# Negated maxima and transposed scores in two parts of two row groups each

## The edit

The two parts are g = 0 (row groups 0 and 1) and g = 1 (row groups 2 and 3). `minus_max`, `scores_t` and `aux` are each called once per part. The first `minus_max` needs the maxima of its two row groups and those of the image rows; it stands between two `weighted` calls. The first `exps` waits for the first part of the transposed scores, the third for the second part, and the fifth for the image keys. ScalarE's second `aux` stands behind the first `exps`.

```diff
-            def minus_max(n, u):
+            def minus_max(n, u, g):
-                pe.wait_ge(dv_S, n * 3 + 3)
-                mm(bank[REST][:, 0:TXT], mmax[u], negid16[:], start=True, stop=True)
-                for c in range(4):
+                pe.wait_ge(dv_S, n * 3 + (2 + g))
+                mm(bank[REST][64 * g:64 * g + 64, 0:TXT], mmax[u][:, 2 * g:2 * g + 2, :], negid16[:], start=True, stop=True)
+                for c in (2 * g, 2 * g + 1):
                     r = slice(32 * c, 32 * c + IMG)
                     last = mm(bank[REST][32 * c:32 * c + 32, TXT:S], mimg[u][r, :], negid16[r, 32 * c:32 * c + IMG], start=True, stop=True)
                 last.then_inc(pe_A, 1)
-            def scores_t(n, u, par):
-                wait_alone(pe, ac_aux, n + 1)
+            def scores_t(n, u, par, g):
+                wait_alone(pe, ac_aux, n * 2 + (g + 1))
                 for j in range(HJ):
                     for k in range(3):
-                        for c in range(4):
+                        for c in (2 * g, 2 * g + 1):
...
                 weighted(n - 1, 0, 1)
+                minus_max(n, 1, 0)
                 weighted(n - 1, 0, 2)
-                minus_max(n, 1)
+                scores_t(n, 1, par, 0)
+                minus_max(n, 1, 1)
                 if not last_:
                     chunk(k + 1, 4)
-                scores_t(n, 1, par)
+                scores_t(n, 1, par, 1)
                 image_scores_t(n, 1, par)
...
                 weighted(n - 1, 1, 1)
+                minus_max(n, 0, 0)
                 weighted(n - 1, 1, 2)
-                minus_max(n, 0)
+                scores_t(n, 0, 1 - par, 0)
+                minus_max(n, 0, 1)
                 chunk(k + 2, 0)
-                scores_t(n, 0, 1 - par)
+                scores_t(n, 0, 1 - par, 1)
                 image_scores_t(n, 0, 1 - par)
...
-            def aux(n, u):
-                act.wait_ge(pe_A, n + 1)
-                actf(amax[u], bank[REST][:, 0:S], ACT.Copy).then_inc(ac_aux, 1)
+            def aux(n, u, g):
+                act.wait_ge(pe_A, n * 2 + (g + 1))
+                r = slice(64 * g, 64 * g + 64)
+                actf(amax[u][r, :], bank[REST][r, 0:S], ACT.Copy).then_inc(ac_aux, 1)
...
-                if c % 4 == 0:
-                    act.wait_ge(pe_ST, n * 2 + (c // 4 + 1))
+                if c % 2 == 0:
+                    act.wait_ge(pe_ST, n * 3 + (c // 2 + 1))
...
-                aux(n, 1)
+                aux(n, 1, 0)
                 exps(n, 1, 0)
+                aux(n, 1, 1)
                 exps(n, 1, 1)
...
-                    dve.wait_ge(pe_A, n - 1)
+                    dve.wait_ge(pe_A, n * 2 - 2)
```

More of the change, by code:

```diff
@@ L722, in _ @@
             image_scores(0, 0, 0)
+            minus_max(0, 0, 0)
+            scores_t(0, 0, 0, 0)
+            minus_max(0, 0, 1)
             chunk(1, 0)
-            minus_max(0, 0)
             values(0, 0)
-            scores_t(0, 0, 0)
+            scores_t(0, 0, 0, 1)
             chunk(1, 1)
@@ L1017, in _ @@
                     to_xt(IMAGES + 1)
-            aux(0, 0)
+            aux(0, 0, 0)
             exps(0, 0, 0)
+            aux(0, 0, 1)
             exps(0, 0, 1)
@@ L1066, in step @@
                 n = k * 2 + 2
-                aux(n, 0)
+                aux(n, 0, 0)
                 exps(n, 0, 0)
+                aux(n, 0, 1)
                 exps(n, 0, 1)
```

## What the kernel has to compute

```python
h = concat([tokens(x), txt], axis=1)        # 16 samples, 16 image + 128 text rows, 192 features
h = h + attention(layernorm(h))             # 12 heads of 16: softmax(q k^T / 4) v, then a projection
h = h + experts(layernorm(h))               # 8 experts (192 -> 768 -> 192, gelu), the best 2 per row
```

## Where the time went without the edit

| what | value |
|---|---|
| median of 3 runs | 414.3 us (414.21 to 414.99) |
| the profiled execution: time, span | 414.41 us, 412.4 us |
| busy over the span: PE, DVE, ACT, POOL | 84%, 65%, 49%, 53% |
| busy from 130 to 250 us (120 us of attention): PE, DVE, ACT, POOL | 101.93, 101.72, 65.65, 68.37 us |
| granted TensorE clock from 130 to 250 us | 1.00 |

### Profiler output for the unedited kernel

How to read it: one execution, slowest core, us unless ns; L and a number is a source line. 1 busy time by engine, 2 the same in 40 slices (tenths; PEclk the granted TensorE clock), 3 DMA queues, 4 the chain that set the end, 5 groups by cost and what they waited for, 6 DMA issues and landing times. The chain is left out here.

```text
span 412.4 us, 13450 instructions
## 1 busy us (share of the span) xinstructions
PE 348.3 (84%) x4716; PEld 281.2 (68%) x4716; DVE 268.1 (65%) x841; ACT 202.3 (49%) x438; POOL 218.1 (53%) x286
## 2 busy tenths in 40 slices
PE   0896579798888888888888789979999999999980
PEld 0795346465655565665666579769999999999860
DVE  3989545738898989888888795935445454545430
ACT  4435225655655565656562376643635445464320
POOL 4764203633465656656574277754655556545632
PEclk9999668969999999999999999999999999999995
DMA  8974101450414141414101313344544454334221
GB/s 239 256 179 108 64 2 27 115 150 3 135 62 137 58 134 58 134 58 134 58 0 60 101 49 120 137 99 69 75 73 67 63 79 70 53 48 49 31 30 19
DMA packets 29327, 35.07 MB, mean 85 GB/s; under 512 B 3602, under 2 KB 25539, under 8 KB 29283
## 3 DMA queue, kind: packets, MB, share of 16 engines
q1 hardware_dynamic: 20931, 26.32, 22.5%
q0 software_dynamic: 8352, 8.14, 13.3%
HBM read 22.54 MB, written 11.91 MB: 84 GB/s over the span
## 5 line engine op out<-in xcount | busy, mean ns | idle before, releaser
L821 PE MATMUL bank<-area,w1s 128*128 128x256 f16 (+1 forms) x750 | 83.5, 265 | 2.1 <-ACT area L1097 1.4
L1090 ACT ACTIVATE area<-bank 128x512 f16<-128x512 f32 (+1 forms) x75 | 42.3, 564 | 70.5 <-PE bank L821 67.0
L821 PEld LDWEIGHTS bank<-area,w1s 128*128 x750 | 69.0, 98 | 11.6 <-issue 2.7
L836 PE MATMUL bank<-w2s,area 128*128 x828 | 73.1, 246 | 0.7 <-DVE xt L1523 0.6
L836 PEld LDWEIGHTS bank<-w2s,area 128*128 128x128 f16 x828 | 66.4, 98 | 3.5 <-issue 1.0
L1505 DVE TENSOR_TENSOR area<-area 128x512 f16<-128x512 f32 (+1 forms) x75 | 46.2, 643 | 29.7 <-ACT area L1091 29.6
L1759 POOL DMA_INDIRECT routed_rows<-area x36 | 37.0, 1026 | 41.7 <-DVE area L1380 31.6
L1829 POOL DMA_INDIRECT out<-xt,area x25 | 40.3, 1613 | 33.8 <-DMA out<-xt,area 20.8
L1829 POOL DMA_INDIRECT out<-xt x21 | 34.0, 1619 | 30.3 <-DMA out<-xt 20.7
L567 PE MATMUL bank<-xt,wqk 128*128 (+1 forms) x255 | 42.7, 305 | 0.8 <-DVE xt L1227 0.8
L1091 ACT ACTIVATE area<-bank 128x512 f32<-128x512 f32 (+1 forms) x75 | 42.0, 560 | 0.0
(11 more groups left out here) (249 smaller groups left out, 653.9 us busy)
## 6 DMA issues: line engine op xcount, KB each, us to landing
stage<-a_w SPq DMA_DIRECT2D x16, 384.0 KB, 3.3
stage<-a_w SPq DMA_DIRECT2D x16, 192.0 KB, 3.2
area<-routed_rows SPq DMA_DIRECT2D x12, 196.0 KB, 2.5
w2s<-a_tok_w SPq DMA_DIRECT2D x3, 720.0 KB, 13.3
routed_rows<-area SPq DMA_DIRECT2D x9, 196.0 KB
xt<-routed_rows SPq DMA_DIRECT2D x9, 196.0 KB, 3.1
h<-a_txt SPq DMA_DIRECT2D x2, 768.0 KB, 14.5
area<-a_w SPq DMA_DIRECT2D x8, 192.0 KB, 3.3
```

The costliest lines, as they stand in the source:

```text
L821: last = mm(o, w, xe[q][:, t, 0:rows], start=n == 0, stop=n == 4)
L836: last = mm(bank[7][:, D * h:D * h + D], g[q][:, at:at + P], w, start=f == 0 and k == 0 and g is gh, stop=f == FC - 1 and k == 1)
L1090: actf(chunks_of(gh[q], b, rows), src, ACT.Gelu_apprx_tanh)
```

## Measured

The edit cost 0.72% of the run time.

The changed kernel took 416.61 us (median of 12 executions, 413.70 to 418.66), for 414.25 us (410.49 to 417.74) of the kernel before: ratio 1.0072, interval 1.0039 to 1.0104. So it is slower by 2 to 3 us, where 3 us less were forecast. Ratios and intervals are taken from the executions of each kernel that lie near its quickest one, so a ratio can differ from the quotient of two medians.

The account below looks back on a forecast made before the run. No engine is full in the attention stage; the chain between VectorE, ScalarE and TensorE sets the time. Eight pairs of samples at 0.4 us save about 3 us, giving 411.3 us, range 408.3 to 414.6.

Parts of the forecast that it names:

- the mechanism in the steady samples: Attention stage: first exponentials start some 0.7 us earlier, no longer waiting for the whole set of transposed scores.
- 0.1 for the odd and 0.3 for the even samples: Attention stage: of 0.7 us, 0.3 us reaches the even samples' halving and output projection, 0.1 us VectorE in odd ones.
- TensorE's added work: Transposed scores: 0.55 us more per sample, plus 0.2 to 0.4 us for second negation and tile-shape changes; about 0.9 us.
- the product of eight pairs and 0.4 us: Whole attention stage: eight pairs of samples at 0.4 us give about 3 us; the expert stage starts that much earlier.
- The two waits that were to take up the added work: TensorE's waits before the even samples' output projection (1.01 us) and the odd samples' values (1.21 us) absorb 0.9 us.
- The rival named in the prediction: TensorE's added work before values and next scores does not fit: 0.25 us in 16 samples, 418.3 us; chance of slower 0.17.

## Looking back

### Why the prediction was wrong

**The main cause.** What the change gains from sample 3 on (3.1 us) it loses in the attention stage's first samples. With the old form put back in samples 0 to 2 alone the kernel took 410.96 us, ratio 0.9892; with the new form in those samples alone 418.64 us, ratio 1.0118. The change doubles the time that TensorE needs for the transposed scores, and the first samples have no room for that: in parts of them TensorE runs at half clock (1.2 GHz), in sample 2 after it stood idle for 2.67 us before the change and 3.73 after it. From the first transposed scores of sample 2 to the next sample's scores it took 8.99 us instead of 7.37. With TensorE kept busy by spare matmuls ahead of that sample, in both kernels, the clock stayed at 2.4 GHz and the difference shrank from 1.62 to 0.54 us. The changed kernel with this filling ran in 410.23 us, for 414.17 of the kernel before, and 412.59 of the kernel before with the same filling. In sample 0, where the change costs 1.0 to 1.2 us, that it is the half clock is not shown.

**Right: the mechanism in the steady samples.** It was said that the first exponentials start about 0.7 us earlier and that some of that reaches the next sample. Measured from VectorE's maximum over the sample's image rows, the exponentials of an even sample start 2.94 us later instead of 3.68, so 0.74 us earlier. From sample 3 to sample 15 a sample takes 10.40 us instead of 10.66. That is 0.51 us per pair for 0.4 forecast, though split otherwise, so the nearness of the sum is in part luck: the intervals from an odd to the next even sample gave 0.31 us and the others 0.20, where 0.1 for the odd and 0.3 for the even samples had been said.

**Right: TensorE's added work, at full clock.** Two row groups at a time take as long for half the matmuls (0.66 us) as four for all (0.67 us). About 0.9 us per sample was forecast; TensorE's busy time from 130 to 220 us rose from 77.98 to 87.19 us, counted per sample (10.66 and 10.40 us) some 0.85 us more. It fitted into the waits, of which 0.29 us were left before the output projection and 0.34 us before the values. The Trainium skill says in its page "TensorE: Matmul & The Clock Gate", section "Why this matters for your kernels", that matmuls of few rows laid on distinct row groups run at the same time; the traces agree, and the change gives up half of that.

**Wrong: eight pairs of samples taken as alike.** The step that failed is the product of eight pairs and 0.4 us, with the added work fitting everywhere. The two waits that were to take up the added work (1.01 and 1.21 us) came from a pair in the middle of the stage, at full clock. Samples 0 to 2 differ in two ways. The granted clock is half in parts of them, so that each half of the transposed scores takes 1.2 us in sample 2. And in sample 2 ScalarE, which waits 3.55 us for a weight's DMA, copies the first maxima only after it has split that weight: at 85.28 us, when VectorE had ended the last of them at 81.67. A split start brings nothing there, and the second copy and second half come on top. The change also moves a projection of 0.79 us out of TensorE's idle time to between the two halves, where it takes 1.38 us at half clock. So instead of 0.2 us gained, sample 0 lost 1.0 to 1.2 us and sample 2 lost 1.6 to 2.2. The prediction rests on no row of the stage's start; there the granted clock of the kernel before, 0.76 on the mean from 78 to 92 us, shows the difference. The rival named in the prediction, that the added work would not fit (0.25 us in each of 16 samples), was right in kind; it held in two samples and not in all sixteen.

**The size.** In traces with like clocks the new form loses 1.0 to 1.2 us in sample 0 and 1.6 to 1.9 us in sample 2, gets 0.3 to 0.5 us back in sample 1 and gains 3.1 us from sample 3 on: by this alone the change would come out 0.3 to 1.0 us faster. The timed loss is 0.7% in one set of executions and none in another (ratio 0.9996, 0.9952 to 1.0039). The times also charge the new form in samples 0 to 2 with more than the traces show inside them: 4.5 us where it is the only change (418.64 for 414.15 us), and 4.6 to 5.7 us between the changed kernel (415.52 and 416.61) and the one with the old form there (410.96), with intervals of some 2 us either way. The times of single executions go with their mean clock: twelve of the changed kernel, of one program, ranged from 413.70 us at a mean clock of 0.959 to 418.66 us at 0.942. Two traces of the changed kernel differ by 3.8 us in the start of sample 0, with a granted clock of 0.55 and 0.91 from 39 to 58 us, and two of the kernel before by 1.4 us in one up-projection of the expert stage (3.45 and 4.82). The mean clock was 0.951 and 0.957 in the two sets of the changed kernel and 0.961 in seventeen executions of the kernel before. Whether the change itself makes such falls likelier outside samples 0 to 2 is open; no trace shows it.

### What to carry to other kernels

Splitting a step into two so that the next engine starts sooner costs the engine that had worked on both parts at once. Price the split at the lowest clock that any repetition runs at, and read the first repetitions by themselves: their waits are others than those of the steady state. Where a split pays only in the steady samples, use the old form for the first ones; here that alone turned a result between 0 and +0.7% into -1.1%. Look also at what the split moves: a piece of work that filled idle time ahead of a step may cost time behind it.

### What the runs showed of the hardware

Idle time of TensorE was paid for afterwards here. In sample 2 of the kernel before TensorE waited 2.67 us before its transposed scores, and the 36 matmuls then took 1.20 us in place of 0.67 (83.49 to 84.69, against 80.50 to 81.17 with the wait filled). In the changed kernel eighteen spare matmuls of 432 columns took 3.46 us, ended before the operands came, and kept the granted clock at 1.00 from 78 to 92 us, for 0.76 without them. The Trainium skill says in "TensorE: Matmul & The Clock Gate", section "What's actually happening", that the array's clock is gated by how busy it has lately been; these runs agree.

The same idle time does not always bring the same fall. Before the up-projection at 275 us TensorE stood idle 1.59 us, made six short transposes and waited 0.74 us; in one trace of the kernel before the clock stayed at full (3.45 us for 30 matmuls), in another, after 1.82 and 0.74 us, it fell (4.82 us).

```profile
273.32 0.51 PE L806 MATMUL bank<-id,xt 128*128 128x128 f16 x6 [1.59 <-DMA xt<-routed_rows]
```

```profile
273.70 0.51 PE L806 MATMUL bank<-id,xt 128*128 128x128 f16 x6 [1.82 <-DMA xt<-routed_rows]
```

The length of the wait did not decide it. In the second trace of the changed kernel a first wait of 1.57 us was followed by the fall (5.11 us), and in the trace of the changed kernel with the spare matmuls one of 1.74 us was not (3.45 us).
